# A two-layer decoder on one core: a later place for the opening's loads, and the context's 64-row second chunk on both halves of the array's rows

## The diff under test

The opening block loads only the first share of x and the query, key and value weights. The other shares, the other weights and the bias folding move into the self-attention stage, and the weights of later stages are issued between that stage's context loads; the row factors of x are made for the first eight samples first and for the rest after the first group's normalisation. In the writer, the context's second chunk and its weights lie twice, on rows 0 to 63 and 64 to 127. Of the two key tiles, and of the first two value tiles, one multiplies the second chunk on the low rows and the other on the top rows, each into a bank of its own; the third value tile keeps 128 rows with zeros. The keys of a sample begin when both banks have been read.

```diff
-                for i in range(XP):
-                    sp.dma_start(x[:, i * per:(i + 1) * per, :],
-                                 d["x"][i * per:(i + 1) * per].rearrange("b t d -> t b d")).then_inc(x_loaded[i], 16)
-                for dst, src in setup_loads:
-                    sp.dma_start(dst, src, allow_slow_non_contiguous=True).then_inc(loads, 16)
...
-                for dst, src in later_loads:
-                    sp.dma_start(dst, src, allow_slow_non_contiguous=True).then_inc(later, 16)
...
+                load_x(sp, 0)
+                for dst, src in qk_loads:
+                    sp.dma_start(dst, src, allow_slow_non_contiguous=True).then_inc(qk_loaded, 16)
+                sp.dma_start(w.v[:], d["L0_attn_W_v"].rearrange("(k p) n -> p k n", p=P)).then_inc(wv_loaded, 16)
...
             @block.sync
             def _(sp):
+                for i in range(1, e.XP):
+                    e.load_x(sp, i)
+                    if i == 1:
+                        e.load_setup(sp)
                 for b in range(B):
+                    if CROWS <= b < CROWS + e.LATERS:
+                        e.load_later(sp, b - CROWS)
...
                 for s in range(GROUP):
                     norm(0, s)
+                for part in range(1, e.XP):
+                    stats(part)
+                dve.wait_ge(x_stats, e.XP)
+                row_factors(Chain(dve, rest_pre), rest_std, rest_asked, X0, B)
                 for j in FIRST:
                     job(0, *j)
...
-            for k in range(2):
-                m = P if k == 0 else C1
-                sp.dma_start(ctxT[0:m, r, k, :], d["ctx_T"][k * P:k * P + m, b, :]).then_inc(ctx_loaded[r], 16)
+            sp.dma_start(ctxT[:, r, 0, :], d["ctx_T"][0:P, b, :]).then_inc(ctx_loaded[r], 16)
+            for at in (slice(0, C1), slice(C1, P)):
+                sp.dma_start(ctxT[at, r, 1, :], d["ctx_T"][P:DC, b, :]).then_inc(ctx_loaded[r], 16)
...
+        low, top = slice(0, C1), slice(C1, P)
+        cT = ctxT[:, i % TURNED]
+        values = (V02[i % 2][0:KB, 0:D], V1[i % 2][0:KB, 0:D], V02[i % 2][0:KB, D:2 * D])
+        pe.wait_ge(v02_ready, ONE + least(i - 1))
+        pe.wait_ge(v1_ready, ONE + least(i - 1))
+        for j, rows in enumerate((low, top)):
+            pe.matmul(values[j], cT[rows, 1, j * KB:(j + 1) * KB], a.wv_twice[rows, :], start=True, stop=False)
+        pe.wait_ge(k_low, ONE + 2 * i)
+        for m, rows in enumerate((low, top)):
+            pe.matmul(KEYS[m][:, 0:NKV], a.wkh[rows, 1, m, :], cT[rows, 1, :], start=True, stop=False)
         for m in range(2):
-            pe.wait_ge(k_low, ONE + least(2 * i + m - 1))
-            for k in range(2):
-                last = pe.matmul(KEYS[m][:, 0:NKV], a.wkh[:, k, m, :], ctxT[:, i % TURNED, k, :],
-                                 start=(k == 0), stop=(k == 1))
-            last.then_inc(k_ps, 1)
...
+            pe.matmul(KEYS[m][:, 0:NKV], a.wkh[:, 0, m, :], cT[:, 0, :], start=False, stop=True).then_inc(k_ps, 1)
+        pe.matmul(values[1], cT[:, 0, KB:2 * KB], a.wv[:, 0, :], start=False, stop=True).then_inc(v1_ps, 1)
+        pe.matmul(values[0], cT[:, 0, 0:KB], a.wv[:, 0, :], start=False, stop=True)
+        for k in range(2):
+            last = pe.matmul(values[2], cT[:, k, 2 * KB:3 * KB], a.wv[:, k, :], start=(k == 0), stop=(k == 1))
+        last.then_inc(v02_ps, 1)
...
     def presets(dve):
-        if layer == 0:
-            dve.memset(ctxT[C1:P, :, 1, :], 0.0).then_inc(preset, 1)
-        else:
-            dve.memset(cnat[:, :, :, DC:CW], 0.0).then_inc(preset, 1)
         dve.memset(v[:], 0.0).then_inc(preset, 1)
...
+        for j in range(NJ):
+            row = (first + i) * NJ + j
+            last = dve.tensor_scalar(cnat[:, r, j, DC:CW], cnat[:, r, j, P:DC], e.cmv[:, row, 0:1],
+                                     e.crstd[:, row:row + 1], ALU.subtract, ALU.mult)
+        last.then_inc(cn_twice, 1)
+        dve.wait_ge(cn_twice, ONE + i + 1)
```

More of the change, by code:

```diff
@@ L137, in decoder @@
             a.wv = sb(f"x{n}_wv", [P, 2, D])
+            a.wv_twice = sb(f"x{n}_wv_twice", [P, D])
             a.bq = sb(f"x{n}_bq", [P, KD])
@@ L170, in decoder @@
         XP = 4
-        x_loaded = [sem(f"x_loaded{i}") for i in range(XP)]
-        loads = sem("setup_loads")
+        x_loaded = [nc.alloc_semaphore(name=f"x_loaded{i}") for i in range(XP)]
+        qk_loaded = nc.alloc_semaphore(name="w_q_k_loaded")
+        wv_loaded = nc.alloc_semaphore(name="w_v_loaded")
+        loads = nc.alloc_semaphore(name="setup_loads")
         later = nc.alloc_semaphore(name="later_loads")
         const_ready = sem("const_ready")
-        fold_ps = sem("fold_ps")
         def cols(ap, k):
@@ L183, in rows @@
             return ap.partition_broadcast(parts)
-        setup_loads = [
[L186 to L190, removed]
+        qk_loads = [
+            (w.q[:], d["L0_Wq"].rearrange("(k p) n -> p k n", p=P)),
+            (w.bq[:], cols(d["L0_bq"], 4)),
+            (w.k[:], d["L0_Wk"].rearrange("(k p) n -> p k n", p=P)),
+            (w.bk[:], cols(d["L0_bk"], 4)),
+        ]
+        setup_loads = [
             (w.o[:], d["L0_attn_W_out"].rearrange("(k p) n -> p k n", p=P)),
@@ L204, in decoder @@
             (xa[0].wk[0:C1, 1, :], d["L0_xWk_T"][P:DC, :]),
+            (xa[0].wk[C1:P, 1, :], d["L0_xWk_T"][P:DC, :]),
+            (xa[0].wv_twice[0:C1, :], d["L0_xWv_T"][P:DC, :]),
+            (xa[0].wv_twice[C1:P, :], d["L0_xWv_T"][P:DC, :]),
             (xa[0].wv[:, 0, :], d["L0_xWv_T"][0:P, :]),
@@ L220, in decoder @@
             (xa[1].wk[0:C1, 1, :], d["L1_xattn_Wk"][P:DC, :]),
+            (xa[1].wk[C1:P, 1, :], d["L1_xattn_Wk"][P:DC, :]),
+            (xa[1].wv_twice[0:C1, :], d["L1_xattn_Wv"][P:DC, :]),
+            (xa[1].wv_twice[C1:P, :], d["L1_xattn_Wv"][P:DC, :]),
             (xa[1].wv[:, 0, :], d["L1_xattn_Wv"][0:P, :]),
@@ L227, in decoder @@
             (xa[1].gb[0:C1, 5:6], d["L1_xattn_tnorm_g"][P:DC].rearrange("(p a) -> p a", a=1)),
+            (xa[1].gb[C1:P, 5:6], d["L1_xattn_tnorm_g"][P:DC].rearrange("(p a) -> p a", a=1)),
             (xa[1].gb[:, 6:7], cols(d["L1_xattn_tnorm_b"][0:P], 1)),
@@ L233, in decoder @@
         turned_bias = nc.dram_tensor("biases_by_head", [len(head_biases), KD * P], F32, kind="Internal").ap()
-        bias_turned = sem("bias_turned")
+        bias_turned = nc.alloc_semaphore(name="bias_turned")
         later_n = 16 * (len(later_loads) + len(head_biases))
+        LATER = 3
         def residual_stats(dve, b, col=None):
@@ L241, in residual_stats, with load_x, load_setup, turn_biases @@
                 dve.memset(scratch[0:T, col:col + 1], 0.0)
-            dve.bn_stats(stat6[:, b, :], x[:, b, :])
+            return dve.bn_stats(stat6[:, b, :], x[:, b, :])
+        def load_x(sp, i):
+            per = B // XP
+            sp.dma_start(x[:, i * per:(i + 1) * per, :],
+                         d["x"][i * per:(i + 1) * per].rearrange("b t d -> t b d")).then_inc(x_loaded[i], 16)
+        def load_setup(sp):
+            for dst, src in setup_loads:
+                sp.dma_start(dst, src, allow_slow_non_contiguous=True).then_inc(loads, 16)
+        def turn_biases(sp):
+            for i, (_, src) in enumerate(head_biases):
+                for h in range(2):
+                    sp.dma_start(turned_bias[i].rearrange("(d k p h) -> h d k p", d=XD, k=KD, h=2)[h],
+                                 src.rearrange("(p h d) k -> h d k p", h=2, d=XD)[h],
+                                 allow_slow_non_contiguous=True).then_inc(bias_turned, 16)
+        def load_turned(sp):
+            sp.wait_ge(bias_turned, 32 * len(head_biases))
+            for i, (dst, _) in enumerate(head_biases):
+                sp.dma_start(dst[:], turned_bias[i].rearrange("(q h) -> q h", h=2)).then_inc(later, 16)
+        def load_later(sp, part):
+            for dst, src in later_loads[part * LATER:(part + 1) * LATER]:
+                sp.dma_start(dst, src, allow_slow_non_contiguous=True).then_inc(later, 16)
         with nc.Block() as block:
@@ L246, in _ @@
             def _(sp):
-                per = B // XP
-                for i in range(XP):
-                    sp.dma_start(x[:, i * per:(i + 1) * per, :],
-                                 d["x"][i * per:(i + 1) * per].rearrange("b t d -> t b d")).then_inc(x_loaded[i], 16)
-                for dst, src in setup_loads:
-                    sp.dma_start(dst, src, allow_slow_non_contiguous=True).then_inc(loads, 16)
[L253 to L257, removed]
-                for dst, src in later_loads:
-                    sp.dma_start(dst, src, allow_slow_non_contiguous=True).then_inc(later, 16)
-                sp.wait_ge(bias_turned, 32 * len(head_biases))
-                for i, (dst, _) in enumerate(head_biases):
-                    sp.dma_start(dst[:], turned_bias[i].rearrange("(q h) -> q h", h=2)).then_inc(later, 16)
+                load_x(sp, 0)
+                for dst, src in qk_loads:
```

(144 more changed lines are left out.)

## What the kernel has to compute

```python
# x: 32 samples x 112 tokens x 256;  ctx_768: 32 x 375 x 192 here
x = x + attn0(layernorm(x))                       # 8 heads of 64
x = x + xattn0(layernorm(x), ctx_768)
    # k = context @ Wk.T + bk ; v = context @ Wv.T + bv     (192 -> 256)
x = x + experts0(layernorm(x))
x = x + gated_attn1(x)
x = x + xattn1(x, ctx_768)
    # xfn = layer_norm(xf, tnorm_g, tnorm_b) ; k = xfn @ Wk + bk ; v = xfn @ Wv + bv
x = x + experts1(x)
```

## The kernel as it stood

| what | value |
|---|---|
| time, median of 3 runs | 3013.89 us (3011.1 to 3017.01) |
| the profiled execution: time, span | 3013.78 us, 3010.9 us |
| TensorE busy | 2674.9 us, 89% of the span |
| VectorE, ScalarE busy | 1510.3 us, 1123.1 us |
| mean granted TensorE clock | 0.927 of full speed |
| statistics of the first eight samples (VectorE) | 7.53 us to 10.24 us |
| writer of the first layer, TensorE's first and last key product | 432.8 us, 631.1 us |
| writer of the second layer, the same | 1731.2 us, 1912.0 us |

### Profiler output for the unedited kernel

How to read it: one execution, slowest core, us unless ns; L and a number is a source line. 1 busy time by engine, 2 the same in 40 slices (tenths; PEclk the granted TensorE clock), 3 DMA queues, 4 the chain that set the end, 5 groups by cost and what they waited for, 6 DMA issues and landing times. The chain is left out here.

```text
span 3010.9 us, 57167 instructions
## 1 busy us (share of the span) xinstructions
PE 2674.9 (89%) x19192; PEld 2155.3 (72%) x19192; DVE 1510.3 (50%) x3250; ACT 1123.1 (37%) x2377; POOL 602.0 (20%) x652
## 2 busy tenths in 40 slices
PE   2899979879999986899999799899799999759992
PEld 1555556658888876788888677566588888758881
DVE  2777765546767656000000166555577777453334
ACT  0333325335555540233333244322355555302220
POOL 0000000013333320222222110000133333005552
PEclk8999989989999995899999899999899999659996
DMA  5011116677777741455555598300388888216667
GB/s 141 24 28 28 28 62 221 236 219 193 190 187 190 187 111 55 140 193 183 183 194 196 161 311 291 114 1 1 87 208 205 206 205 205 63 39 209 209 206 202
DMA packets 285295, 460.07 MB, mean 153 GB/s; under 512 B 74386, under 2 KB 213108, under 8 KB 285156
## 3 DMA queue, kind: packets, MB, share of 16 engines
q1 hardware_dynamic: 268388, 408.98, 47.7%
q0 software_dynamic: 16768, 49.30, 4.9%
HBM read 339.13 MB, written 119.02 MB: 152 GB/s over the span
## 5 line engine op out<-in xcount | busy, mean ns | idle before, releaser
L1364 ACT ACTIVATE x_probT<-banks 125x448 f32<-125x448 f32 x768 | 418.7, 545 | 381.1 <-PE banks L1261 371.5
L1464 DVE TENSOR_REDUCE x_neg_max<-banks 112x2 f32<-112x750 f32 x512 | 455.3, 931 | 91.7 <-PE banks L1245 91.7
L1986 PE MATMUL banks<-f_xT,f_w 128*128 128x256 f32 (+1 forms) x1680 | 369.9, 377 | 22.6 <-DMA f_b<-in_L_ffn_b 9.5
L1986 PEld LDWEIGHTS banks<-f_xT,f_w 128*128 128x128 f32 x1680 | 310.4, 196 | 75.7 <-issue 10.7
L1410 POOL TENSOR_TENSOR x_diag<-ident,x_neg_max 112x448 fp32r<-112x448 f32 x256 | 241.4, 943 | 579.2 <-DVE x_neg_max L1464 550.0
L1998 PE MATMUL banks<-f_w,f_hT 128*128 128x256 f32 x1584 | 354.4, 380 | 0.0
L1259 PE MATMUL banks<-x_diag,x_ones 112*125 112x448 f32 x768 | 323.3, 421 | 0.7 <-ACT x_probT L1364 0.6
L1998 PEld LDWEIGHTS banks<-f_w,f_hT 128*128 128x128 f32 x1584 | 296.3, 191 | 37.5
L1261 PEld LDWEIGHTS banks<-x_qP,x_kP 128*125 128x125 f32 x1536 | 289.6, 189 | 14.8
L1261 PE MATMUL banks<-x_qP,x_kP 128*125 128x224 f32 x1536 | 290.2, 270 | 0.0
L1245 PE MATMUL banks<-x_kP,x_qP 128*112 128x376 f32 x1024 | 262.8, 339 | 9.7 <-DMA x_qP<-q_halves 8.9
(11 more groups left out here) (308 smaller groups left out, 3925.6 us busy)
## 6 DMA issues: line engine op xcount, KB each, us to landing
x_kP<-k_halves SPq DMA_DIRECT2D x512, 188.0 KB, 3.6
f_w<-in_L_ffn_w SPq DMA_DIRECT2D x70, 1024.0 KB, 7.7
f_w<-in_L_ffn_w SPq DMA_DIRECT2D x70, 512.0 KB, 4.8
x_qP<-q_halves SPq DMA_DIRECT2D x512, 56.0 KB, 3.3
x_v<-v_rows SPq DMA_DIRECT2D x64, 408.0 KB, 3.2
k_halves<-p_halves SPq DMA_DIRECT2D x32, 752.0 KB, 3.6
k_halves<-f_d_halves SPq DMA_DIRECT2D x32, 752.0 KB, 4.6
q_halves<-x_q_halves SPq DMA_DIRECT2D x64, 224.0 KB, 2.3
```

Of the source, the lines that this page charges most:

```text
L1364: act.activation(probT[:, u % 2, c].rearrange("k h t -> k (h t)"), ST[i % 2][0:KB, 0:HU * T], ACT.Exp).then_inc(exp_done, 1)
L1464: dve.tensor_reduce(mx[:, u % RING, 2 * pair:2 * pair + 2], psum[0:T, 2 * pair:2 * pair + 2, 0:NKV], AX_X, ALU.max, negate=True).then_inc( ...
L1986: last = pe.matmul(bank[1 + f % 3][:, 0:width], w1[:, r, k, f * P:(f + 1) * P], xT[:, r, k, 0:width], start=(k == 0), stop=(k == KD - 1))
```

## Measured

Change in run time: -3.0%.

The changed kernel takes 2923.13 us (median of four runs, 2920.28 to 2926.35) against 3012.49 us for the kernel before. The ratio is 0.9704, with a 95% interval from 0.9685 to 0.9723: about 89 us faster (0.0296 of 3012.49), between 83 and 95 us. The forecast was 2948 us with a range from 2922 to 2974 us, so the time lies at the low edge of the range and the gain is a third larger than the 66 us foreseen.

The account below looks back on a forecast made before the run. The prediction took TensorE, or the road to its first product, to set the time in the opening and both writers; 37 + 14 + 13 + 2 = 66 us saved gave 2948 us, between 2922 and 2974 us.

Parts of the forecast that it names:

- the dropped preset: First writer: no longer doing the preset was to save some 2 us, on top of 13 us from TensorE work.
- The opening, forecast 37 us: Opening: with three of four x loads gone, the first transpose comes near 19 to 20 us, about 37 us earlier.
- The pair of products, forecast 0.75 us a sample: Both writers: paired 64-row products, partly concurrent, save about 0.75 us of TensorE a sample, 24 us in 32 samples.
- The second writer, forecast 14 us: Second writer: of 24 us TensorE saving, 14 us counted, as a DMA share of 0.93 leaves little room.
- The first writer, forecast 13 + 2 us: First writer: of 24 us, 13 us counted, as TensorE idles 6 of 60 us; plus 2 us for the preset.
- The strongest way to slower: Halves run serially, joint bank wait adds 1.5 us to 64 samples, late loads cost 37 us: near 3110 us; slower 0.02.

## Looking back

### Why the prediction was right in kind and too small in size

The main cause of the 89 us is twofold. The opening no longer loads everything before TensorE's first product: with the new opening and the old writer the kernel took 2975.65 us, 34 to 38 us less than before. And in both key and value stages two of a sample's products now run at once with two others, on different halves of the array's rows: with the pairs put on the same rows and nothing else changed, the kernel took 2987.76 us against 2923.13 us. The changed stages are 23.4 us (first) and 21.5 us (second) shorter than before; in the first a part of this comes from the new order of the products.

The forecast was 66 us, and the time lies only 1 us above the low end of its range. That is luck more than precision: against forecast terms of 37, 14, 13 and 2 us the opening gave 42.4 us (at the end of self-attention), the second stage 21.5, the first 23.4 and the dropped preset 0.2 us, so the three large terms all missed to the same side.

**The opening, forecast 37 us.** The path was right but for one link: last load needed, barriers, statistics of the first eight samples, row factors, first transpose. The statistics waited for the first share of x to land, at 6.52 us, 0.75 us after the barrier (ScalarE's first instruction behind it starts at 5.77 us), so a still earlier end of the issue would not have brought them forward. The tail was foreseen at 7.4 + 2.7 = 10.1 us and took 10.0 us (3.98 to 13.94 us), the wait made up for by row factors of eight samples in place of 32. Too long was the issue of the loads, estimated to end at 9 us; and 9 + 10.1 us is 19.1 us, which would have been a gain of 38.5 us, not 37. In the kernel before, the query weights took 3.76 us to issue behind four loads of x (two lines of the issuing queue):

```profile
0.80 5.45 SPq L249 DMA_DIRECT2D x_res<-in_x  x4
6.29 3.76 SPq L252 DMA_DIRECT2D w_q<-in_L_Wq  x1
```

Behind one load they took 0.55 us, and the issue ended at 4.0 us. The first transpose thus came 43.7 us earlier, not 37. That nearly all of it would reach the end held in the changed kernel: self-attention's last row statistics start at 383.5 us instead of 425.9 us, 42.4 us earlier. With the old writer 40.0 us were left at the first key split and 34 to 38 us in the whole time; why less is open.

**The pair of products, forecast 0.75 us a sample.** It measured 0.67 to 0.68 us (5.76 to 5.09 us), near the forecast but for another reason. The forecast read incomplete overlap from self-attention's 112-column score products, but 0.75 us does not follow from them: they took 0.58 us where no overlap would take 0.8 us and full overlap 0.4 us, which is 55% of the possible gain, and 55% of 1.05 us is 0.58 us. That the figure came near is luck. For the 256- and 375-column products overlap is nearly complete: the value pair takes 0.53 us against 0.97 us on the same rows, the key pair 0.73 against 1.34 us, together 1.05 us less. What takes part of it back is the 64-row form: with pairs on the same rows a sample took 6.14 us, 0.38 us more than before. By the starts, 0.18 us lie in the four 64-row products (2.31 us, where two value and two key products took 2.13 us in proportion before), 0.10 us in the 128-row key products behind them (1.37 against 1.27 us) and 0.09 us in the six transposes ahead of them (0.73 against 0.64 us).

The Trainium skill's page "TensorEngine Tiling (Array Packing)" (Theoretical Speedup) gives up to 2 times for a contraction of at most 64 rows. The traces agree for the pairs: 0.97 / 0.53 and 1.34 / 0.73 are both 1.8. The same page (Key Properties) says that changing the tiling mode drains the engine. The 0.19 us around the 64-row products would fit that, though no run here tests it; the 0.18 us within them, where all four have the same form, needs another cause, and no run here tells which.

**The second writer, forecast 14 us; the step that failed.** The forecast took 24 us of TensorE saving down to 14 because a DMA share of 0.93 "leaves little room". The stage gave 21.5 us, all that TensorE saved (32 times 0.67 to 0.68 us is 21.4 to 21.8). The transfers went from 303 to 346 GB/s and their share read 1.05: the rate rose by 14%, and the change needed 13% (5.76 against 5.09 us). The idea was not empty, only placed too early. With one more value product of each sample left out, the stage stayed at 157 us while TensorE's busy time fell from 110 to 103 of 110 us and ScalarE's waits for key stores rose from 16.6 to 35.8 us. So the change spent nearly all the room there was. That the key stores and not VectorE (busy in 96 of the 110 us) are the limit now is read from these waits; no run changed the transfers.

The Trainium skill's page "DMA: Bandwidth & Descriptors" (Where 436 GB/s comes from) puts the limit between a core and its memory at about 358 GB/s, a stack's 716 GB/s divided by two cores. The 342 to 345 GB/s over 110 us, unmoved by less TensorE work, lie just below it, but slices of 2.75 us in that window of the changed kernel reach 376 GB/s, so the traces do not show it as a ceiling.

**The first writer, forecast 13 + 2 us; the other step that failed.** The forecast discounted the saving because TensorE already stood idle there behind VectorE's residual work. The stage gave 23.4 us. The idle time did not absorb the saving, since TensorE's products stand in series with that work. VectorE's timeline shows the cycle of two samples, first before the change and then after it:

```profile
521.82 0.42 DVE L962 COPY p_v<-banks 125x256 f32<-125x256 f32 x1 [1.37 <-PE banks L884]
522.17 1.22 DVE L1046 TENSOR_TENSOR sa_y<-sa_y,w_ln_g 112x1024 f32<-112x1024 f32 x1
...
527.32 1.11 DVE L957 SCALAR_TENSOR_TENSOR p_halves<-banks,x_bk,p_halves 128x375 fp32r<-128x375 f32 x2
...
533.45 0.42 DVE L962 COPY p_v<-banks 125x256 f32<-125x256 f32 x1 [1.38 <-PE banks L884]
```

```profile
466.89 0.41 DVE L1042 COPY p_v<-banks 125x256 f32<-125x256 f32 x1
467.22 1.22 DVE L1126 TENSOR_TENSOR sa_y<-sa_y,w_ln_g 112x1024 f32<-112x1024 f32 x1
...
472.37 1.11 DVE L1037 SCALAR_TENSOR_TENSOR p_halves<-banks,x_bk,p_halves 128x375 fp32r<-128x375 f32 x2
...
477.06 0.42 DVE L1042 COPY p_v<-banks 125x256 f32<-125x256 f32 x1
```

VectorE copies values, finishes four samples of the residual (5.15 us), then splits the keys that TensorE waits for; only then do the next keys and values come, whose copy starts the cycle again. The finish is as long as before, but from its key splitting to the values' copy it is 4.69 us instead of 6.13 us, and the cycle is 10.17 us instead of 11.63 us. So the products shorten the cycle although TensorE idles in it. Before, the copy waited 1.38 us for the last value products; after, VectorE copies another tile and starts right behind its splitting, so the last value product is no longer in this cycle. With the last value tile's second chunk left out the cycle stayed at 10.17 us and the stage shortened by 3.1 us only.

Part of the cycle's gain is due to that new order. With the pairs on the same rows the cycle was 11.00 us:

```profile
473.89 0.42 DVE L1042 COPY p_v<-banks 125x256 f32<-125x256 f32 x1
...
484.89 0.42 DVE L1042 COPY p_v<-banks 125x256 f32<-125x256 f32 x1
```

TensorE was then busy in all of 40 us (480 to 520 us). So 0.63 of the cycle's 1.46 us came without rows working at once and 0.83 us with it. That whole stage still took 195.8 us, as before, since outside this cycle TensorE needed 5.50 us a sample instead of 5.11 us.

The 2 us for the dropped preset did not show as foreseen. From self-attention's last row statistics to TensorE's first product of the stage it is 5.6 us instead of 6.9 us (383.5 to 389.1 us, before 425.9 to 432.8 us), but the 64-row products now stand ahead of the keys, and to the first key split it is 9.7 us instead of 9.9 us.

**The strongest way to slower** (halves one after the other, both banks awaited, late loads) did not occur. Its first condition was met in the run with both products of a pair on the same rows: the second writer became 11.9 us longer than before (191.1 against 179.2 us), but the first no longer, and with the early opening the whole was still faster than before.

### What to carry to other kernels

Two multiplications of at most 64 rows each can go on different halves of the array's rows into different banks, and then cost about the time of one (0.53 against 0.97 us here); count a few tenths of a microsecond for the change of form (0.38 us a sample here), so that without a partner the short form was slower than padding with zeros. Before discounting a saving for idle time or for a busy resource, look whether the saved work is in series with what the engine waits for, and how much faster the resource has been seen to go. And load ahead of the first product only what it needs.

### What the runs showed of the hardware

A DMA share near 0.93 was not the ceiling: the same stage ran at a share of 1.04 to 1.05 and 342 to 346 GB/s, and there it stayed when TensorE had less to do. A 64-row product was not cheaper than one padded to 128 rows when it had no partner: four of them took 2.31 us where padded ones took 2.13 us. The time to issue a transfer differed with what was issued ahead of it: the same query weights took 3.76 us behind four loads of x and 0.55 us behind one.
